# The key pass of a two-block kernel: normalisation on GpSimd, the softplus sum in PSUM

### What does this kernel compute?

```python
def _gn(v, G=32, eps=1e-5):
    g = v.reshape(B_, G, C_ // G, H_, W_)
    return ((g - mean(g)) / sqrt(var(g) + eps)).reshape(v.shape)

q = softplus(proj(Wq, bq))                # per pixel, 256 -> 256 channels
k = softplus(proj(Wk, bk))
v = proj(Wv, bv)
kv = einsum('bpmn,bpcn->bpmc', k, v)      # sum over all 16384 pixels, per head
norm = 1.0 / einsum('bpnc,bpc->bpn', q, sum(k, -1) + EPS)
out = einsum('bpnm,bpmc,bpn->bpcn', q, kv, norm)
x = x + out
```

### Which lines change?

Three things change in the key pass. GpSimd, and no longer VectorE, scales X to xs, two instructions for each pair, in its own stream ahead of and between the low halves. ScalarE's Ln writes PSUM banks 6 and 7 instead of k_act, and VectorE's sum, ScalarE's high half and VectorE's low half work on those banks; k_sb is only read by Abs and by the sum. The waits follow: the Ln now waits for the low half of two pairs earlier, and two waits on slots of k_sb and k_act are gone.

```diff
+        K_BANK = 6
...
             def attention():
+                def scale_x(u, par):
+
+                    for h in range(HALVES):
+                        ins = nc.gpsimd.tensor_scalar(xs[:, par, h, :], X[:, h, bass.ds(u * 2 * COLS, 2 * COLS)],
+                                                      gn_rstd[:, h:h + 1], gn_shift[:, h:h + 1], ALU.mult, ALU.add)
+                    ins.then_inc(x_scaled, 1)
+
+                def remainder(u, par):
+
+                    pool.wait_ge(x_high, u + 1)
+                    nc.gpsimd.tensor_tensor(x_parts[:, u % X_SLOTS, 1, :, :], xs[:, par, :, :], x_parts[:, u % X_SLOTS, 0, :, :],
+                                            ALU.subtract).then_inc(xs_ready, 1)
+
+                pool.wait_ge(gn_ready, 2)
+                scale_x(0, 0)
+                scale_x(1, 1)
                 for u in range(PAIRS):
-
-                    pool.wait_ge(x_high, u + 1)
-                    nc.gpsimd.tensor_tensor(x_parts[:, u % X_SLOTS, 1, :, :], xs[:, u % 2, :, :], x_parts[:, u % X_SLOTS, 0, :, :],
-                                            ALU.subtract).then_inc(xs_ready, 1)
+                    remainder(u, u % 2)
+                    if u + 2 < PAIRS:
+
+                        pool.wait_ge(xs_ready, u + 1)
+                        scale_x(u + 2, u % 2)
...
                     act.wait_ge(kz_biased, u + 1)
-                    if u >= 2:
-
-                        act.wait_ge(k_ready, u - 1)
                     nc.scalar.activation(k_act[:, par, :], k, ACT.Abs).then_inc(k_abs, 1)
...
                     act.wait_ge(k_exp, u + 1)
-                    nc.scalar.activation(k_act[:, par, :], k_act[:, par, :], ACT.Ln, bias=1.0).then_inc(kl_ready, 1)
+                    if u >= 2:
+
+                        act.wait_ge(k_split, u - 1)
+                    nc.scalar.activation(ps[:, K_BANK + par, :], k_act[:, par, :], ACT.Ln, bias=1.0).then_inc(kl_ready, 1)
...
-                    nc.scalar.activation(k_parts[:, par, 0, :, :], k_sb[:, u % K_SLOTS, :, :], ACT.Identity,
+                    nc.scalar.activation(k_parts[:, par, 0, :, :], ps[:, K_BANK + par, :].rearrange("p (t m) -> p t m", t=2), ACT.Identity,
                                          scale=w_scale[:, UP_K:UP_K + 1]).then_inc(k_high, 1)
...
                     dve.wait_ge(kz_mm, u + 1)
-                    if u >= K_SLOTS:
-
-                        dve.wait_ge(k_split, u - K_SLOTS + 1)
...
-                    k = k_sb[:, u % K_SLOTS, :, :].rearrange("p t m -> p (t m)")
-                    nc.vector.scalar_tensor_tensor(k, k, 0.0, k_act[:, par, :], ALU.max, ALU.add).then_inc(k_ready, 1)
+                    k = ps[:, K_BANK + par, :]
+                    nc.vector.scalar_tensor_tensor(k, k_sb[:, u % K_SLOTS, :, :].rearrange("p t m -> p (t m)"), 0.0, k,
+                                                   ALU.max, ALU.add).then_inc(k_ready, 1)
...
-                    nc.vector.scalar_tensor_tensor(k_parts[:, par, 1, :, :], k_sb[:, u % K_SLOTS, :, :], w_scale[:, UP_K:UP_K + 1],
+                    nc.vector.scalar_tensor_tensor(k_parts[:, par, 1, :, :], ps[:, K_BANK + par, :].rearrange("p (t m) -> p t m", t=2), w_scale[:, UP_K:UP_K + 1],
                                                    k_parts[:, par, 0, :, :], ALU.mult, ALU.subtract).then_inc(k_split, 1)
...
                 for u in range(2):
-                    scale_x(u, u)
                     round_x(u, u)
                 for u in range(PAIRS + 2):
-                    if u + 2 < PAIRS:
-                        scale_x(u + 2, u % 2)
                     if u < PAIRS:
                         k_bias(u, u % 2)
```

More of the change, by code:

```diff
@@ L933, in attention @@
                 nc.vector.memset(xt_parts[:, :, :, 1, CH:XO], 0.0)
[L935 to L943, removed]
                 def round_x(u, par):
```

### What did one profiled run look like?

The page is one execution under the profiler, slowest core; times in us unless marked ns, Lnnn a source line. Parts: engine busy times, 40 slices in busy tenths (PEclk is TensorE's granted clock), DMA queues, the critical chain, the costliest instruction groups (busy, mean ns, idle before and its releaser), DMA issues.

```text
span 857.6 us, 16277 instructions; the slowest of 8 cores (851.1 to 857.6 us)
## 1 busy us (share of the span) xinstructions
PE 742.1 (87%) x6252; PEld 624.7 (73%) x6252; DVE 727.2 (85%) x918; ACT 600.9 (70%) x1189; POOL 488.8 (57%) x272
## 2 busy tenths in 40 slices
PE   1008999999999999999678888888888999999997
PEld 0005899999999999999557777777777677777775
DVE  5774999999999999999799999999999545555555
ACT  0003566667667776776368888888888899999995
POOL 0400898999999999898443434434434144444443
PEclk9999999999999999999899999999999999999999
DMA  8980000000000000000022222221223155555553
GB/s 237 317 298 5 1 2 1 2 1 2 1 2 1 2 1 2 1 2 1 25 74 74 64 75 67 69 75 63 75 74 95 67 172 197 197 199 200 201 205 129
DMA packets 58483, 70.25 MB, mean 82 GB/s; under 512 B 3108, under 2 KB 36776, under 8 KB 58408
## 3 DMA queue, kind: packets, MB, share of 16 engines
q1 hardware_dynamic: 58408, 69.22, 24.8%
HBM read 35.39 MB, written 33.82 MB: 81 GB/s over the span
## 4 chain that ended last, share of the span: by engine, by line
PE 58%; DVE 30%; SPq 4%; DMA 3%; issue 2%; ACT 1%; DVEq 1%; POOLq 0%; ACTq 0%
PE ps L1206 16%; DVE arena L972 11%; PE ps L1326 9%; PE ps L1171 7%; PE ps L1375 7%; PE ps L1200 6%; DVE arena L960 5%; DVE arena L967 4%; DVE arena L941 4%; PE ps L1116 4%; SPq L337 3%; PE ps L1156 3%; PE ps L1387 3%; DMA X<-x_in 3%; DVE arena L952 3%; DVE arena L867 2%
## 5 line engine op out<-in xcount | busy, mean ns | idle before, releaser
L867 DVE TENSOR_TENSOR arena<-ps,arena 128x1536 f32<-128x1536 f32 (+1 forms) x192 | 296.1, 1573 | 10.9 <-PE ps L1200 6.1
L418 POOL TENSOR_TENSOR arena<-arena 128x512 f16<-128x512 f32 x64 | 97.5, 1524 | 153.6 <-DVE arena L952 153.6
L405 POOL TENSOR_TENSOR place<-arena 128x1536 f32<-128x1536 f32 x32 | 110.9, 3467 | 61.8 <-DVE arena L867 61.8
L426 POOL TENSOR_TENSOR arena<-arena 128x512 f32<-128x512 f32 x64 | 81.2, 1269 | 100.4 <-ACT arena L652 100.4
L1307 PE MATMUL ps<-arena 128*128 128x257 f16 x768 | 96.0, 274 | 35.5 <-DVE arena L972 34.3
L1206 PE MATMUL ps<-consts,arena 128*128 128x128 f32 x896 | 116.2, 278 | 1.7 <-DVE arena L867 1.2
L405 POOL TENSOR_TENSOR arena<-arena 128x1536 f32<-128x1536 f32 x31 | 107.7, 3476 | 9.5 <-DVE arena L867 9.3
L1206 PEld LDWEIGHTS ps<-consts,arena 128*128 128x128 f32 x896 | 100.9, 143 | 15.0 <-issue 12.9
L1307 PEld LDWEIGHTS ps<-arena 128*128 128x128 f16 x768 | 69.6, 97 | 55.3 <-DVE arena L972 45.1
L972 DVE SCALAR_TENSOR_TENSOR arena<-arena,w_scale 128x512 f16<-128x512 f32 x64 | 101.6, 1588 | 0.1
L1286 PE MATMUL ps<-wk_parts,arena 128*128 128x256 f16 x768 | 94.3, 272 | 2.7 <-POOL arena L418 2.7
(11 more groups left out here) (156 smaller groups left out, 1510.3 us busy)
## 6 DMA issues: line engine op xcount, KB each, us to landing
x_store<-arena SPq DMA_DIRECT2D x64, 256.0 KB, 2.3
arena<-x_store SPq DMA_DIRECT2D x64, 256.0 KB, 3.1
out_dram<-X SPq DMA_DIRECT2D x31, 512.0 KB, 3.2
X<-x_in SPq DMA_DIRECT2D x13, 1024.0 KB, 25.4
X<-x_in SPq DMA_DIRECT2D x6, 512.0 KB, 17.1
consts<-consts_in SPq DMA_DIRECT2D x1, 616.0 KB
out_dram<-X SPq DMA_DIRECT2D x2, 256.0 KB, 2.1
arena<-wk_in SPq DMA_DIRECT2D x1, 256.0 KB, 8.2
```

Of the source, the lines that this page charges most:

```text
L405: nc.gpsimd.tensor_tensor(total, prod[:, rows, 0:KW, :], prod[:, rows, 2 * KW:TAPS, :], ALU.add).then_inc(sum_two, 1)
L418: nc.gpsimd.tensor_tensor(x_parts[:, u % X_SLOTS, 1, :, :], xs[:, u % 2, :, :], x_parts[:, u % X_SLOTS, 0, :, :], ALU.subtract).then_inc(x ...
L426: nc.gpsimd.tensor_tensor(q_sb[:, par, h, :], q_sb[:, par, h, :], q_act[:, par, h, :], ALU.add).then_inc(q_ready, 1)
L867: return nc.vector.tensor_tensor(prod[:, r:r + 2, tap:tap + taps, :].rearrange("p r k (g c) -> p r k g c", c=GC), weight[:, :, weights_at: ...
```

### How long did it take before?

| | |
|---|---|
| time before, median of 3 (lowest to highest) | 859.47 us (859.09 to 859.79) |
| span of the profiled execution, slowest core | 857.6 us (cores 851.1 to 857.6) |
| TensorE busy | 742.1 us, 87% |
| VectorE (DVE) busy | 727.2 us, 85% |
| ScalarE (ACT) busy | 600.9 us, 70% |
| GpSimd (POOL) busy | 488.8 us, 57% |

### What did the forecast say?

GpSimd was to bound the key pass: 1.26 + 1.75 + 0.33 + 0.1 = 3.44 us per pair, 0.37 less, so 23 us over some 62 pairs, less 1.5 us: 859.5 - 21.5 = 838 us, 8 in 10 between 822 and 868 us.

### What happened to the run time?

Run time went down by 4.9%.

| | before | after |
|---|---|---|
| median of 4 runs (lowest to highest) | 859.33 us (859.09 to 859.79) | 816.29 us (815.03 to 817.90) |
| span of the profiled execution | 857.6 us | 814.8 us |
| VectorE (DVE) busy | 727.2 us | 639.6 us |
| ScalarE (ACT) busy | 600.9 us | 594.8 us |
| GpSimd (POOL) busy | 488.8 us | 535.7 us |

The ratio of the times is 0.9506, with a 95% interval of 0.949 to 0.9522.

The account below looks back on a forecast made before the run.

Parts of the forecast that it names:

- The low half's wait for GpSimd goes, and VectorE is left with about 2.3 us of work per pair.: Key pass: scaling's 0.65 us leaves VectorE; one low-half input in PSUM ends its wait, leaving about 2.3 us per pair.
- GpSimd becomes the tightest, at 3.44 us per pair.: Key pass: GpSimd's work per pair was to set the pace at 3.44 us, 0.37 less than before.
- subtraction: GpSimd's subtraction in each key-pass pair, taken to need 1.26 us undisturbed.
- two scalings: GpSimd's new scalings of 256 columns per key-pass pair: 0.8 to 0.94 us each, 1.75 us together as an estimate.
- slot for VectorE's rounding: Key pass: VectorE's rounding was said to be unable to run beside GpSimd's scaling, adding 0.33 us per pair.
- gaps: Gaps in GpSimd's key-pass work, taken to add 0.1 us per pair.
- The strongest way to a slower end: Key-pass scalings with two operations cost 1.4 us apiece: GpSimd needs 4.49 us per pair, kernel 902 us; slower overall: 0.25.
- If the scalings are cheaper, ScalarE holds the pace at 3.20 us or a little over, which gives 823 to 827 us.: Key pass: with cheaper GpSimd scalings, ScalarE's need (3.81 - 0.61 = 3.20 us) sets 3.2 to 3.3 us per pair.
- TensorE's bound, at most 3.26 us: Key pass: TensorE's need per pair, taken as 3.81 - 0.55 = 3.26 us at most.
- The sum.: Whole kernel: 0.37 us less over some 62 key-pass pairs, 23 us, less 1.5 us at the start: 859.5 - 21.5 = 838 us.
- the 1.5 us expected: Start of the key pass: the slower first scalings on GpSimd were to cost 1.5 us.

### Why was the prediction right in its direction and too small in its size?

**What caused the gain.** Before the change VectorE set the pace of the key pass, at 3.81 us for each pair of rows. 1.56 us of that was the low half of k, an instruction that takes 0.74 us when GpSimd is idle. It waited for GpSimd's subtraction because both of its inputs lay in SBUF. With the softplus sum in PSUM, one input lies there, and the instruction takes 0.74 us beside a running subtraction. With this part of the change alone, and the scaling left on VectorE, the kernel took 817.46 us (ratio to the kernel before 0.9521, 0.9499 to 0.9543), and with the whole change 816.29 us (0.9506, 0.949 to 0.9522). With the scaling moved to GpSimd alone it took 837.64 us (0.9756), since the low half then still took 1.64 us. So the sum in PSUM is enough for the whole gain; moving the scaling gives about half of it when it stands alone, and nothing measurable on top.

The page "SBUF — State Buffer" of the Trainium skill states under "Who interferes with whom" that a VectorE instruction with two inputs in SBUF contends with a GpSimd instruction that reads SBUF, and that one with at most one input there, outside the two-port modes, does not. These runs agree on both sides: 1.64 us with two inputs, 0.74 us with one. The same page of the Trainium skill states under "Summary: rules for kernel authors" that the second of two such instructions to issue is blocked until the first finishes. The trace agrees in which of the two grew: where VectorE's sum had two inputs in SBUF and started 0.16 us ahead, it was the subtraction that took 1.54 us instead of 1.16.

**The low half's wait for GpSimd goes, and VectorE is left with about 2.3 us of work per pair.** Right. VectorE idled none of the stretch from 440 to 660 us before and 21% of the stage after, so it works about 2.4 us of 3.08. The prediction did not ask what this part does without the other. With the scaling kept, VectorE's work is 0.65 + 0.66 + 0.33 + 0.61 + 0.66 = 2.91 us per pair by its starts, an estimate, and that is already less than the 3.08 us that TensorE needs.

**GpSimd becomes the tightest, at 3.44 us per pair.** This is the step that failed. GpSimd is not the tightest after the change: it works about 2.4 us per pair and idles 0.73 us. The terms of the predicted sum:

| term | predicted | measured |
|---|---|---|
| subtraction | 1.26 us | 1.16 us |
| two scalings | 1.75 us | 1.09 us |
| slot for VectorE's rounding | 0.33 us | about 0.04 us, in a kernel whose GpSimd had no time to spare |
| gaps | 0.10 us | about 0.1 us |

The 1.26 us called undisturbed came from the start of the pass, where VectorE's scaling had started ahead of the subtraction and ran beside it; at the start of the kernel the same operation on as many columns takes 1.15 us. The scaling was priced from a form with one operation, and that form is the slow one: with it in the key pass 256 columns took 0.95 us, against 0.55 us for multiply and add by two scalars. The strongest way to a slower end was that two operations cost more than one; on GpSimd these runs show the opposite. And even with the slow form, close to the price that had been expected, GpSimd needed only 3.09 us per pair and the kernel took 821.27 us (ratio 0.953, on a chip where the kernel before took 861.87 us). So the price was not all of the miss: the slot for the rounding should not have been added. In that kernel the rounding ended 0.19 us after the next scalings had started, and they took 1.87 us, against 1.83 us for two of the same form at the start of the kernel. The rounding itself took 1.13 us instead of 0.42, so nearly all of the wait fell on VectorE, and VectorE had the time. How the rounding and the start of the next GpSimd instruction can share the same 0.19 us was not tested.

**If the scalings are cheaper, ScalarE holds the pace at 3.20 us or a little over, which gives 823 to 827 us.** Missed as well, by a mis-sized term, and this is what put the measured time outside the range: with GpSimd's terms right, the prediction would have said 823 us and still not 816. ScalarE's need had been taken as the period less its wait, 3.81 - 0.61 us, which counts the last instruction before the wait, the Ln, by its whole duration of 0.62 us. When the next one is ready it starts about 0.1 us before that duration is over: in the kernel after, the Exp takes 0.64 us and the next instruction starts 0.53 us behind it. Another 0.04 us is the high half of k: its input now lies in PSUM, and it takes 0.57 us from start to start instead of 0.61. With a third of the k times x matmuls left out ScalarE never idled, and its need was 3.05 us. TensorE's bound, at most 3.26 us, held, but it was loose for the same reason: it counted the last group of matmuls before the wait by its duration of 0.61 us, and back to back the next group starts 0.44 us behind. TensorE needs 3.08 us. With ScalarE's Exp left out the pace stayed at 3.09 us and ScalarE waited 0.41 us per pair for TensorE, so TensorE sets the pace after the change, with ScalarE 0.03 us behind. The upper end of this step was also added up loosely: 827 us belongs to 3.26 us per pair, and 3.3 us would give about 829 us by the prediction's own sum.

**The sum.** The pace fell by 3.81 - 3.08 = 0.73 us and not by 0.37. Over the 62 pairs of the prediction that is 45.3 us. The start of the pass became 1.8 us slower, against the 1.5 us expected, and 45.3 - 1.8 = 43.5 us is close to the 43.0 us measured. That 1.5 us came so close was in part luck: the slower scalings cost 1.0 us in the profiled execution, and the other 0.8 us stands behind the first matmuls, for which TensorE's granted clock was 0.50; the prediction had not counted it.

### What carries over to other kernels?

Where an instruction takes much longer beside another engine than alone, take away what makes them meet (here, move one operand to PSUM) before moving work between engines; it can be worth more than the work moved: here 42 us of the kernel against 21 us. Read an engine's own need from the distance between starts in a stretch where it never waits, not from the period less the wait or from sums of durations. Price a GpSimd instruction from a row of exactly its form, and don't add to its need the wait that another engine, which has time to spare, will bear.

### What did the runs show of the hardware that was not expected?

- On GpSimd a multiply by a scalar of each partition took longer than a multiply and an add: 0.95 against 0.55 us for 256 columns of f32, and 1.56 against 0.69 us for 512 (the last with a constant as the second scalar).
- ScalarE's durations grew with no more work when it set the pace. With a third of k times x left out its instructions lasted 1.0 to 1.4 us, while their starts stayed 3.05 us apart per pair for five of them, so the durations overlapped:

```profile
543.29 1.04 ACT L612 ACTIVATE arena<-arena 128x512 f32<-128x512 f32 x1
543.81 1.43 ACT L639 COPY arena<-ps 128x1024 f16<-128x1024 f16 x1
```

The Abs (L612) lasts 1.04 us, against 0.63 us in the kernel after, but the copy starts 0.52 us after it. The distance between starts, and not the duration, is what an instruction costs here. Why the durations grow was not tested.
